# Attention on one core: the products with V moved between the scores of the two heads

### Which function is being tuned?

```python
x = _gn(x)                                   # per image, 32 groups
q, k, v = split(x @ qkv_w.T + qkv_b)         # (8, 12, 1024, 64) each
bias = rel_h_attn[..., :, None] + rel_w_attn[..., None, :]   # q . rel_pos rows
scores = einsum('bnqd,bnkd->bnqk', q, k) * HD ** -0.5 + bias
attn = softmax(scores, axis=-1)
out = einsum('bnqk,bnkd->bnqd', attn, v)
return x_in + out @ proj_w.T + proj_b
```

### Which lines change?

In the steps kb = 2 to 6 of each pair, `values` of the step before is called behind the third score product (the last of head 0) and no longer behind the sixth. In the steps kb = 1 and kb = 7 it stays where it was, and in step 0 it isn't touched either. All instructions and waits are the same ones; only their order on TensorE differs.

```diff
                     scores(n, s, i // 3, kb, i % 3)
+                    if i == 2 and 1 < kb < KB - 1:
+                        values(n, s, kb - 1)
                 tile(6)
                 if kb == 1 and positive(n):
                     pe.wait_ge(raw_out, n)
-                values(n, s, kb - 1)
+                if kb in (1, KB - 1):
+                    values(n, s, kb - 1)
                 if kb == 1 and positive(n):
                     denominators(n - 1)
                 tile(7)
```

### Where does the old version spend its time?

One profiled execution on the slowest core, in us unless ns is written; L12 is line 12 of the kernel. 1 busy time (PEld: TensorE's weight loads), 2 busy tenths in 40 slices (PEclk: granted clock), 3 DMA queues, 4 the chain that ended last, 5 costly groups with the idle time before them and its releaser, 6 DMA issues. The chain is left out here.

```text
span 4141.4 us, 54140 instructions
## 1 busy us (share of the span) xinstructions
PE 3990.3 (96%) x17552; PEld 2763.9 (67%) x17552; DVE 1928.8 (47%) x2504; ACT 1735.4 (42%) x1908; POOL 1869.3 (45%) x782
## 2 busy tenths in 40 slices
PE   6999999999988999999999999999999999988999
PEld 5889888898874555555555555555555555546887
DVE  5222212212115655565665665665565566652332
ACT  3212112122115555555555555555555555541111
POOL 1000000000004777777777777777777777770000
PEclk9999999999997999999999999999999999998999
DMA  5333333423335544555544444445555544425554
GB/s 200 124 121 127 138 113 131 145 96 142 108 110 138 126 123 126 128 126 127 124 122 122 122 122 122 122 122 127 128 128 126 125 125 122 116 59 198 193 187 157
DMA packets 446207, 540.51 MB, mean 131 GB/s; under 512 B 237965, under 2 KB 288141, under 8 KB 445001
## 3 DMA queue, kind: packets, MB, share of 16 engines
q1 hardware_dynamic: 446152, 539.79, 45.7%
HBM read 312.02 MB, written 227.26 MB: 130 GB/s over the span
## 5 line engine op out<-in xcount | busy, mean ns | idle before, releaser
L747 DVE TENSOR_REDUCE half_max<-aux 128x1 f32<-128x512 f32 x1504 | 1011.7, 688 | 885.1 <-PE aux L844 865.1
L635 POOL TENSOR_TENSOR prob_sum<-prob_sum,prob 128x1024 f32<-128x1024 f32 x576 | 1371.5, 2411 | 23.3 <-POOL q_lo L477 18.4
L697 ACT ACTIVATE prob<-ps_s 128x1024 f32<-128x1024 f32 x768 | 781.7, 1025 | 826.6 <-PE ps_s L868 807.0
L879 PE MATMUL ps_o<-prob,v 128*64 128x512 f32 x3072 | 743.6, 605 | 0.0
L844 PE MATMUL aux<-k_hi,q_hi 128*128 128x512 f32 x1504 | 579.1, 411 | 2.4 <-DVE half_max L747 2.4
L610 POOL MEMSET offs<- 128x128 f32 x1 | 0.2, 204 | 1198.1 <-POOLq L67 1198.1
L868 PE MATMUL ps_s<-q_hi,k_hi 128*128 128x512 f32 x1536 | 501.1, 407 | 19.5 <-ACT prob L697 19.5
L868 PE MATMUL ps_s<-q_max,k_lo 128*128 128x512 f32 x1536 | 482.3, 395 | 0.0
L632 POOL TENSOR_TENSOR prob_sum<-prob 128x1024 f32<-128x1024 f32 x96 | 227.3, 2390 | 559.3 <-PE aux L900 529.6
L868 PE MATMUL ps_s<-q_lo,k_hi 128*128 128x512 f32 x1536 | 478.4, 392 | 0.0
L347 PE MATMUL ps_qkv<-x_hi,w_hi 128*128 128x512 f32 x1152 | 449.7, 390 | 10.3 <-issue 9.2
(11 more groups left out here) (84 smaller groups left out, 4604.8 us busy)
## 6 DMA issues: line engine op xcount, KB each, us to landing
rel_d<-offs SPq DMA_DIRECT2D x96, 512.0 KB, 2.9
q_hi_d<-out_slots SPq DMA_DIRECT2D x96, 256.0 KB, 2.1
q_lo_d<-out_slots SPq DMA_DIRECT2D x96, 256.0 KB, 2.3
k_hi_d<-out_slots SPq DMA_DIRECT2D x96, 256.0 KB, 2.1
k_lo_d<-out_slots SPq DMA_DIRECT2D x96, 256.0 KB, 2.3
v_d<-out_slots SPq DMA_DIRECT2D x128, 192.0 KB, 2.1
qp<-q_hi_d SPq DMA_DIRECT2D x48, 512.0 KB, 6.3
qp<-q_lo_d SPq DMA_DIRECT2D x48, 512.0 KB, 7.9
```

What stands on the lines that cost most here:

```text
L635: nc.gpsimd.tensor_tensor(prob_sum[:, e, :], prob_sum[:, e, :], prob[:, e, kb % SLOTS, :], ALU.add).then_inc(sums[e], 1)
L697: nc.scalar.activation(prob[:, e, kb % SLOTS, :], ps_s[:, e, :], ACT.Exp).then_inc(exp_done, 1)
L747: nc.vector.reduce_max(half_max[:, t:t + 1], aux[:, (t % 2) * HALF:(t % 2 + 1) * HALF], AX_X).then_inc(max_done, 1)
L879: mm = nc.tensor.matmul(ps_o[own[e], cols], v[s][:, kb, own[e]], prob[:, e, kb % SLOTS, cols], start=(kb == 0), stop=(kb == KB - 1))
```

### How fast was the old version?

| what | value |
|---|---|
| median of 3 runs | 4141.29 us (4140.77 to 4145.56) |
| profiled execution, its own time | 4143.49 us |
| its span | 4141.4 us |
| TensorE busy in the span | 3990.3 us (96%) |
| VectorE, ScalarE, GpSimd busy | 1928.8, 1735.4, 1869.3 us |
| granted TensorE clock, 1500 to 3500 us | 1.00 |
| TensorE busy, 1500 to 3500 us | 1956.27 us of 2000 |
| one pair, 2505.87 to 2555.87 us: VectorE's 32 row maxima | 21.5 us busy, 688 ns each |
| the same pair: TensorE's waits | 0.3 us for an exponential, 0.8 us for a copy of the offsets |
| exponential of one head and step | 1025 ns |

### What did the forecast say?

The prediction took TensorE to bound the attention stage. Five boundaries a pair at 1.0 us, in 47 pairs, add 235 us: 4141 + 235 = 4376; it stated 4372 us, between 4320 and 4425.

### What happened to the run time?

The kernel now needs 4.7% more time.

The changed kernel takes 4339.86 us (median of 4 runs, 4337.45 to 4340.17); the kernel before takes 4142.9 us (median of 4 runs, the three of the table above and one more, 4140.77 to 4145.56). The ratio is 1.0474, with a 95% interval of 1.0462 to 1.0486: 197 us slower. The time lies in the predicted range; the rise is 197 us where the sum said 235.

The account below looks back on a forecast made before the run.

Parts of the forecast that it names:

- the sum: Whole kernel: 1.0 us at each of five boundaries a pair, in 47 pairs, 235 us on 4141, giving 4376.
- TensorE sets the time, so a wait is paid in full: Attention stage: TensorE waits only 1.1 us in a pair of about 50 us, so any added wait costs its full length.
- Three tiles back to back: Step boundaries behind kb = 2 to 6: tiles at 6, 7 and next 0 follow the tile at 5; 0 starts 0.92 us late.
- The size of a boundary: Each step boundary: the last tile 0.92 us late, matmuls after a wait about 0.1 longer, taken as 1.0 us.
- two of its terms: Tile to maximum and back: 0.54 us from tile start to maximum start, some 0.14 from maximum end to matmul.
- The 0.1 us for the matmul after a wait: TensorE at each boundary: a matmul after a wait runs about 0.1 us longer.
- The products wait for no exponential: Moved products with V: the second head's exponential, 1.03 us, is done while the next step's first scores run.
- The rival: Step boundaries: maxima return sooner or TensorE's queue hides them, so time stays at 4141 us; within 0.2% given 0.03.

### Why was the prediction right, and which term of it was too large?

**The main cause.** The change makes the kernel 197 us slower (4142.9 to 4339.86 us), because the tiles for the next pair's row maxima lose their cover. Each tile goes to one of two halves of aux and needs the maximum of the tile two before it. The way from a tile to its maximum and back takes 1.17 us. Before, the products with V (1.87 us of TensorE) stood in the middle of the closely spaced tiles, and the maxima came back under them. With the products moved forward, three tiles stand in a row, the third wants to start 0.46 us behind the first, and TensorE waits for VectorE at each of five boundaries a pair. With the products left where the change put them and only the tiles placed around them again, the kernel took 4146.7 us, like the kernel before (4145.34 us beside it).

**TensorE sets the time, so a wait is paid in full.** This was right. In a pair of 50.81 us TensorE waited 1.1 us; the pair is now 54.95 us, and 47 pairs give 195 of the 197 us.

**Three tiles back to back (places 6, 7 and 0 of the next step), the third late.** Right as well, in place and in number: five boundaries in 47 pairs are 235, and the trace shows 238 waits of a tile's matmul for a row maximum, against 4 before. With the products at the end of the step and a row of three tiles made in three steps a pair by hand, the kernel lost 117 us, 0.83 us a row.

**The size of a boundary: 1.0 us predicted, 0.84 measured.** This is the term that was mis-sized: 197 us over 235 boundaries is 0.84 us each. In the trace of the changed kernel the first tile of a row starts at 2521.95, its maximum 0.43 us later, at 2522.38, and takes 0.69, and the third tile starts 0.05 us after its end, at 2523.12. That is 1.17 us where 0.46 was wanted, so 0.71 late. The prediction had 0.92, as two of its terms were read from rows of tiles that stand otherwise:

- From the start of a tile to that of its maximum it took 0.54 us. That row is of a tile right behind the products; a tile among scores has 0.42 to 0.43 (2521.26 to 2521.68, 2521.95 to 2522.38).
- From the end of a maximum to the matmul it took 0.14 us: 0.05 to the weight load and 0.09 from there to the matmul. But in the row that it read, the matmul wasn't held up by the maximum. It started 0.47 us behind the start of the two score products ahead of it, which is their usual length:

```profile
2539.08 0.63 PE L868 MATMUL ps_s<-q_max,k_lo 128*128 128x512 f32 x2
2539.46 0.19 PEld L844 LDWEIGHTS aux<-k_hi,q_hi 128*128 128x128 f32 x1 [0.18 <-DVE half_max L747]
2539.55 0.41 PE L844 MATMUL aux<-k_hi,q_hi 128*128 128x512 f32 x1
```

Where the matmul does wait for the maximum, it starts with its weight load, both at 2523.12. Put right, the two terms take 0.11 and 0.09 us off, which leaves 0.72 for the 0.71 measured. The 0.1 us for the matmul after a wait was right: 0.34 us to the next start (2523.12 to 2523.46) and not 0.23. Together 0.82 us a boundary. Both terms erred to the same side, so that the sum's rise of 235 us is 38 us too large, and the range (4320 to 4425 us) was wide enough to hold that. The stated 4372 us lies 4 us under the prediction's own sum of 4376, without a reason given.

**The products wait for no exponential.** Right: the weight loads of the products waited 2.4 us for exponentials before and 2.1 after, and the score products 19.5 and 17.5. ScalarE's waits for GpSimd's sums grew from 12.6 to 93.8 us, but off the path. With a row of three tiles made by hand and the products in their old place the kernel lost 117 us, and these waits were 8.8 us. With maxima over 128 columns the change still cost 98 us (4141.55 to 4239.95 us) though those waits were all but gone (in that run ScalarE's exponentials waited 939.9 us, 935.3 of them for scores, which leaves 4.6).

**The rival, that the maxima return sooner or the queue hides the waits, at 4141 us.** It didn't happen. The maxima did return sooner than the prediction had them, by 0.21 us of 0.92, but that was not enough to hide them. The Trainium skill, "TensorE: Matmul & The Clock Gate", Step-by-step: what each phase is for, says that matmuls stay in program order and only weight loads are pulled ahead. By that, the scores behind a waiting tile can't pass it, and the trace agrees: at the boundaries of the pair read, the scores of head 0, whose exponential of the step before is long finished (2519.29 + 1.02 us), start 0.33 to 0.34 us behind the waiting tile and never ahead of it. The Trainium skill, "TensorE: Matmul & The Clock Gate", Back-to-back issue gap, gives 512/2.4 + 2.5, about 216 ns, between single matmuls of 512 columns at full clock, and about 131 ns for a sustained stream of weight loads and matmuls. Here such a stream of tiles and scores runs at 0.22 to 0.23 us a matmul, which agrees with the first figure and not with the second, and the measurement decides.

**What the maximum's length is worth.** With 0.29 us instead of 0.69 the boundary cost 98.4 us / 235 = 0.42 us, against 0.84. The difference of 0.42 is about the 0.40 us by which the maximum is shorter: the third tile of a row waits for the maximum of the first, and the way to that maximum and back contains its length once. Its start didn't move, 0.43 us after its tile with either length, so it had not queued behind another maximum before. What stays is the rest of the way (0.43 + 0.29 + 0.06 = 0.78 us for a tile that is wanted 0.46 us later) and the 0.1 us after the wait.

### What carries over to other kernels?

When instructions trade places on the engine that sets the time, look at what stood under them: a long piece of work may be the cover of another engine's chain. With two buffers, hold the way of one item (hand-over, work and hand-back) against the distance of every second item, here 1.17 us against 0.46, and place the long piece between items that stand close. A share of busy time doesn't show this: in the changed kernel VectorE was busy for 1081 of the 2000 us from 1500 to 3500 us, and TensorE waited for one of its maxima at every boundary. Move the items together with the piece: here that made the same move cost nothing (4146.7 us against 4145.34).

### What did the runs show that was not expected?

A tile right behind the products with V is handed to VectorE 0.54 us after its start, one among the scores 0.42 to 0.43 us after. This isn't peculiar to the products: in the changed kernel with maxima over 128 columns, a tile behind a mere wait has 0.53 (2527.14 to 2527.67, with VectorE idle for 0.36 us before). In both cases the next matmul also starts some 0.1 us later than usual, 0.33 to 0.35 us behind the tile and not 0.23. Why the two go together is not shown.

Idle time told the cost badly. That in TensorE's own rows (65.7 us) was a third of what the waits cost (197 us), and that of the weight loads before tiles grew by more than the cost (from 12.6 to 242.9 us). Distances between starts gave the cost within 0.02 us a boundary.
